# Every other block of the last combination summed by TensorE with diagonal matrices

## The chip, the cores and the metric

The kernel runs on one core of a Trainium2 chip. The metric is the device time of one execution in microseconds (us). The kernel before takes 656.3 us, the median of three executions (654.32 to 657.1). A profile is a further execution, with the time of every instruction.

## The reference

Four layers are applied to x, of shape (4, 256, 256), so to 1024 tokens of 256 channels. Each layer mixes its tokens by a two-sided scan and sends them through experts. The change lies in the last layer, whose end is this, cut to what matters:

```python
shared = silu(gu[:, :I_sh]) * gu[:, I_sh:] @ se_down_w.T
shared = shared * sigmoid(x @ shared_gate_w.T)
probs = softmax(x @ gate_w.T)
weights, sel = top_k(probs, 4)          # 4 of 60 experts for each token
for each expert e:
    acc = acc + cw_e[:, None] * (h_e @ w2_e.T)
out = x + shared + acc
```

So each token's output row is its input row, plus the gated shared expert's row, plus four expert rows, each multiplied by one weight of that token.

## The kernel before, in words

Everything up to the last layer is untouched. In the last layer the (token, expert) pairs are sorted by expert into 91 tiles of 128 rows. `tile_step` of each engine works on the tiles in a software pipeline: TensorE turns the rows (L696), multiplies them by gate and up weights (L709), turns the hidden values (L717) and multiplies by the down weights (L727); ScalarE and VectorE convert and split operands between them; ScalarE copies each result out of PSUM (L978); GpSimd scatters it to `y_out` in DRAM (L1108), where the row for a token's k-th expert stands at 4 * token + k.

Tokens are held in 8 blocks of 128 (`TT` is 8, one token per partition). Block k of the result is `fin[:, k, :]`, 128 partitions by 256 float32 values, in the memory of `yT`. Its base, residual plus shared expert, comes from `sh_token(k)` on TensorE (two turns of the residual, L660, and six matmuls of the shared expert's down projection, L662), `sh_residual(k)` on ScalarE (L935, a copy) and `sh_add(k)` on VectorE (L1451, the gated add). Blocks 0 to 4 of the base are made before the tiles, blocks 5, 6 and 7 (`EARLY` is 5) after them.

When all scatters have landed, SyncE issues eight loads, one a block, of 512 KB each (L421): they bring the four expert rows of each token back as `yk[:, k, c, :]`, c from 0 to 3, with a semaphore `yk_in[k]` for each block. They stand in one queue, in the order of k. VectorE then runs the last combination (L1536): for each block four operations `fin = yk_c * weight_c + fin`, each of which waits for the one before, in the order k = 0 to 7. The weights stand in `small[:, c, k]`, one value per partition. Each time two blocks are ready (`fin_ready`) SyncE stores them to `out` (L425), four stores of 256 KB; the kernel ends when the last one has landed.

```python
for k in range(TT):
    dve.wait_ge(sh_base, k + 1)
    dve.wait_ge(yk_in[k], 16)
    for c in range(K3):
        ins = v.scalar_tensor_tensor(fin[:, k, :], yk[:, k, c, :], small[:, c, k:k + 1], fin[:, k, :],
                                     ALU.mult, ALU.add)
```

VectorE's program has the three `sh_add` of blocks 5 to 7 ahead of this loop. ScalarE's program ends with the three `sh_residual` of blocks 5 to 7, TensorE's with the three `sh_token`. The order on each engine is the order of the program text; there is no planner.

Of the kernel before, what the change touches and what calls it, by code (L numbers as in the profile page):

```python
# [7 lines left out]
P = 128  # L8
# [6 lines left out]
ALU = mybir.AluOpType  # L15
ACT = mybir.ActivationFunctionType
AX = mybir.AxisListType

B, T, C = 4, 256, 256
# [12 lines left out]
E3, K3 = 60, 4  # L32
# [3 lines left out]
MAXTILES = E3 + (K3 * N - E3) // P  # L36
# [8 lines left out]
XTILES = MAXTILES + MAXTILES % 2  # L45
UNITS = 2 * CH3
AHEAD1 = 4
KNOWN = 24
DOWNS = 8
RING2 = 7  # L50
# [14 lines left out]
def build(nc, t):  # L65
    xs = nc.dram_tensor("xs", (XTILES * P, XW), F32, kind="Internal").ap()
    y_out = nc.dram_tensor("y_out", (K3 * N, C), F32, kind="Internal").ap()
    with ExitStack() as ctx:
        def sb(name, shape, dt=F32):
            return ctx.enter_context(nc.sbuf_tensor(name, shape, dt))  # L70

        def sem(name):
            return ctx.enter_context(nc.semaphore(name))
# [15 lines left out]
        ident = sb("ident", [P, P])  # L89
# [47 lines left out]
        small = sb("small", [P, 8, TT])  # L137
# [30 lines left out]
        late = sb("late", [P, 5 * ring_w])  # L168
        late_at = [0]

        def in_late(n):
# [19 lines left out]
        w13 = [slot[:, 0:wide] for slot in slots] + [arena[:, low + 6 * ring_w:low + 6 * ring_w + wide]]  # L191
        w2 = ([slot[0:IH, wide:ring_w] for slot in slots]
              + [arena[0:IH, high + 2 * ring_w:high + 2 * ring_w + 2 * C]])
        xg = arena[:, 0:XRING * XW].rearrange("p (r c) -> p r c", c=XW)
        o3 = scanbuf[:, 0:ORING * C].rearrange("p (r c) -> p r c", c=C)
        yk = arena[:, 0:TT * K3 * C].rearrange("p (k c n) -> p k c n", c=K3, n=C)
        fin = yT[:, :, :].rearrange("p c (k t) -> p (c k) t", t=C)
# [13 lines left out]
        out_bank = [ps_g, ps_u, ps_w, ps_m]  # L211
# [75 lines left out]
        ht_ps, ht_sb, o_ps, o_sb = sem("ht_ps"), sem("ht_sb"), sem("o_ps"), sem("o_sb")  # L287
        yk_in = [sem(f"yk_in{k}") for k in range(TT)]
        fin_ready, out_done = sem("fin_ready"), sem("out_done")

        block = ctx.enter_context(nc.Block())

# [33 lines left out]
        def prod1(q):  # L326
            return early[:, q, :] if q < AHEAD1 else prod_h[:, q % 2, :]

        def quarter(tile, c, h):
            return tile[:, c, h * HALF:(h + 1) * HALF]  # L330
# [8 lines left out]
        def _(sp):  # L339
# [59 lines left out]
            def expert_of(j):  # L399
                return sp.value_load(te_row[0:1, j:j + 1], min_val=0, max_val=E3 - 1)  # L400

            def load_weights(j, e):

                r = j % RING
                if j >= RING:
                    sp.wait_ge(o_ps, j - (RING - 1))
                sp.dma_start(w13[r], t["w13"][bass.ds(e * P, P), :]).then_inc(w_tile[r], 16)  # L407
                sp.dma_start(w2[r][0:EVEN], t["w2"][bass.ds(e * IH, EVEN), :]).then_inc(w_tile[r], 16)  # L408
                sp.dma_start(w2[r][EVEN:IH], t["w2"][bass.ds(e * IH + EVEN, IH - EVEN), :]).then_inc(w_tile[r], 16)  # L409

            for j in range(RING):
                load_weights(j, expert_of(j))
            early_experts = [expert_of(j) for j in range(RING, RING + KNOWN)]
            for j in range(RING, MAXTILES):
                load_weights(j, early_experts[j - RING] if j < RING + KNOWN else expert_of(j))

# [13 lines left out]
        def _(pe):  # L430
            mm = nc.tensor.matmul
# [61 lines left out]
            for q, (e, h) in enumerate(f0.order):  # L493
# [8 lines left out]
                for c in range(KC):  # L502
                    for k in range(KC):
                        last = mm(quarter(ps_acc, c, h), wring[:, e % 2, k * C + c * P:k * C + (c + 1) * P],  # L504
                                  hid0[:, q % 2, k, :], start=False, stop=(k == KC - 1 and e == E - 1))
# [18 lines left out]
            def gate1(q):  # L524
                if q >= 1:
                    pe.wait_ge(f1.g_read, q)
                project(f1, 1, ps_g, 0, q).then_inc(f1.g_done, 1)

            def up1(q):
                if q >= 1:  # L530
                    pe.wait_ge(f1.u_read, q)
                project(f1, 1, ps_u, C, q).then_inc(f1.u_done, 1)

            def spread1(q):
                j, h = f1.order[q]
                spread(f1, q, j + E, h)

            def down1(q):

                j, h = f1.order[q]  # L540
                if h == 0:
                    if j == 0:
                        pe.wait_ge(x_upd, 4)
                    pe.wait_ge(down_in[j % DOWNS], 16 * (j // DOWNS) + 16)
                pe.wait_ge(f1.p_ready, q + 1)
                for c in range(KC):
                    last = mm(quarter(ps_acc, c, h), wdown[:, j % DOWNS, c * P:(c + 1) * P], prod1(q),
                              start=(j == 0), stop=(j == f1.n - 1))
                last.then_inc(f1.h_used, 1)
# [7 lines left out]
            for k in range(2):  # L557
                pe.wait_ge(rank_in, k + 1)
                for place, kind in ((1, 0), (2, 2)):
                    last = mm(ps_m[:, (2 * place + k) * TT * E:(2 * place + k + 1) * TT * E],  # L560
                              tri[:, kind, :], oh[:, k, :, 0:E], start=True, stop=True)
            last.then_inc(rank_done, 1)
            for q in range(2, AHEAD1):
                gate1(q)
# [4 lines left out]
            spread1(0)  # L569
            gate1(AHEAD1)  # L570
            up1(AHEAD1)
            for q in range(1, AHEAD1 + 1):
                spread1(q)
                down1(q - 1)
            for q in range(AHEAD1 + 1, 2 * f1.n):
                gate1(q)
# [57 lines left out]
            for k in range(TT):  # L634
                for c in range(KC):
                    last = nc.tensor.transpose(ps_acc[:, k // 4, (k % 4) * C + c * P:(k % 4) * C + (c + 1) * P],
                                               yT[:, c, k * P:(k + 1) * P], ident[:, :])
# [18 lines left out]
            def sh_token(k):  # L656

                bank = down_bank[k % 4]
                for c in range(KC):
                    nc.tensor.transpose(bank[:, c * P:(c + 1) * P], xT[:, c, k * P:(k + 1) * P], ident[:, :])  # L660
                for j in range(CH3):
                    last = mm(bank[:, C:2 * C], hid3[:, j, k * P:(k + 1) * P], shw[:, j, 2 * C:3 * C],  # L662
                              start=(j == 0), stop=(j == CH3 - 1))
                last.then_inc(sh_down, 1)

            sh_unit(0)
            for k in range(K3):
                pe.wait_ge(rank_in, 3 + k)
                for ps, kind in ((ps_g, 1), (ps_u, 2)):
                    last = mm(ps[:, 0:TT * E3], tri[:, kind, :], oh[:, k, :, :].rearrange("p t e -> p (t e)"),  # L670
                              start=(k == 0), stop=(k == K3 - 1))
# [77 lines left out]
            for k in range(EARLY, TT):  # L749
                if k - EARLY >= 4:  # L750
                    pe.wait_ge(sh_base, k - 3)
                sh_token(k)


        @block.scalar
        def _(act):
            fn = nc.scalar.activation
# [186 lines left out]
            def split_tile(j, r, lap):  # L944

                act.wait_ge(w_tile[r], 48 * lap + 48)
                if not (isinstance(j, int) and j < 2):
                    act.wait_ge(gu_ps, j - 1)
                nc.scalar.copy(w13_hi[:, r % 2, :], w13[r]).then_inc(wt_hi, 1)  # L949
                act.wait_ge(xt_ps, j + 1)  # L950
                nc.scalar.copy(xg_hi[:, r % 2, :], xt_bank[r % 2]).then_inc(xt_sb, 1)  # L951
# [10 lines left out]
            def tile_step(j, r, lap):  # L962

                static = isinstance(j, int)
                if not static or j + 1 < MAXTILES:
                    split_tile(j + 1, (r + 1) % RING, lap + (r + 1) // RING)
                if j % 2 == 0 and j + AHEAD < MAXTILES:
                    load_x(j + AHEAD)
                if not static or j < MAXTILES:
                    act.wait_ge(gu_ps, j + 1)  # L970
                    if not (static and j < 2):
                        act.wait_ge(h_sb, j - 1)
                    fn(sg3[:, r % 2, :], gu_bank[r % 2][:, 0:I1], ACT.Silu).then_inc(sg_sb, 1)
                if not static or 0 <= j - 2 < MAXTILES:
                    act.wait_ge(o_ps, j - 1)
                    if not (static and j - 2 < ORING):
                        act.wait_ge(o_sent[(j - 2) % ORING], 16 * ((j - 2) // ORING))
                    nc.scalar.copy(o3[:, (j - 2) % ORING, :], o_bank[r % 2]).then_inc(o_sb, 1)  # L978
# [5 lines left out]
            split_tile(0, 0, 0)  # L984
            for j in range(MAXTILES + 2):
                tile_step(j, j % RING, j // RING)
            for k in range(EARLY, TT):
                sh_residual(k)

# [125 lines left out]
        def _(dve):  # L1115
            v = nc.vector
# [414 lines left out]
                sh_add(k)  # L1531
            for k in range(TT):
                dve.wait_ge(sh_base, k + 1)
                dve.wait_ge(yk_in[k], 16)
                for c in range(K3):
                    ins = v.scalar_tensor_tensor(fin[:, k, :], yk[:, k, c, :], small[:, c, k:k + 1], fin[:, k, :],  # L1536
                                                 ALU.mult, ALU.add)
                    if c < K3 - 1:
                        link(ins)
                ins.then_inc(fin_ready, 1)  # L1540
# [82 lines left out]
```

## Time and profile before

| | |
|---|---|
| three executions, median (lowest to highest) | 656.3 us (654.32 to 657.1) |
| the profiled execution, its own time | 654.62 us |
| its span in the profile | 652.8 us |
| TensorE busy | 581.3 us (89% of the span) |
| VectorE busy | 487.8 us (75%) |
| ScalarE busy | 270.8 us (41%) |
| GpSimd busy | 295.8 us (45%) |
| mean granted TensorE clock | 0.939 of full |

The span is from the first to the last instruction seen by the profiler; the execution's own time has 1.8 us more around it. Busy shares are means over the whole span. Matmuls overlap each other, so the sum of their durations is not the time that they take.

### The profile page before, as it was taken

To read this page: it belongs to the slowest core of one execution; us is meant where nothing else is said; L and a number is where in the kernel's file an instruction comes from. 1 tells how busy PE (TensorE), PEld (TensorE's weight loads), DVE (VectorE), ACT (ScalarE), POOL (GpSimd) and SP (SyncE) were. 2 spreads that over 40 slices of the span, in tenths; PEclk is the share of its full clock that TensorE was granted. 3 is DMA by queue.
4 is the path that set the end of the run, shared out by engine and by line. 5 is a ranking of instruction groups with operands and counts; after the bars stand their busy time and mean duration, and the time that the engine had idled before them with its cause. 6 is when DMAs were issued, how large, how long until landed. Compare 5 with 4: busy or idle time off the path is not lost. (4 is left out here: it accounts for less than half of the span.)

```text
span 652.8 us, 9434 instructions
## 1 busy us (share of the span) xinstructions
PE 581.3 (89%) x2439; PEld 405.6 (62%) x2452; DVE 487.8 (75%) x972; ACT 270.8 (41%) x546; POOL 295.8 (45%) x246
## 2 busy tenths in 40 slices
PE   3566799998999999999979997999999999999970
PEld 1445344466566666444454446999999998878960
DVE  6998599957799876499968412787888887766727
ACT  4126100154122226422333121777777776666610
POOL 6994122341334330133310774377777775533620
PEclk9767799979999999999989999899999999999995
DMA  8991001130011021100040698599999999999244
GB/s 290 342 341 64 0 33 33 34 96 26 24 49 48 25 81 33 32 16 2 1 146 0 195 324 273 172 327 300 309 301 291 300 308 304 287 281 271 84 142 181
DMA packets 65084, 103.84 MB, mean 159 GB/s; under 512 B 10485, under 2 KB 37306, under 8 KB 64904
## 3 DMA queue, kind: packets, MB, share of 16 engines
q1 hardware_dynamic: 46616, 82.25, 41.3%
q10 hardware_dynamic: 12512, 12.44, 7.0%
q0 software_dynamic: 5904, 8.56, 4.1%
q8 instruction: 21, 0.34, 0.2%
q14 instruction: 31, 0.25, 0.1%
HBM read 81.18 MB, written 29.74 MB: 170 GB/s over the span
## 5 line engine op out<-in xcount | busy, mean ns | idle before, releaser
L1108 POOL DMA_INDIRECT y_out<-scanbuf,arena x91 | 132.2, 1453 | 92.9 <-ACT scanbuf L978 50.6
L1019 POOL TENSOR_TENSOR scanbuf<-scanbuf,now_n 128x256 f32<-128x256 f32 x24 | 22.6, 940 | 133.4 <-DVE scanbuf L1182 133.4
L1503 DVE TENSOR_TENSOR w_lo<-arena,w_hi 128x704 fp32r<-128x704 f32 x61 | 54.4, 893 | 31.1 <-ACT w_hi L949 31.1
L709 PE MATMUL ps_acc<-w_hi,xg_hi 128*128 128x352 f32 x182 | 67.3, 370 | 4.0 <-DVE w_lo L1503 1.7
L709 PE MATMUL ps_acc<-w_hi,xg_lo 128*128 128x352 f32 x182 | 59.5, 327 | 0.0
L709 PE MATMUL ps_acc<-w_lo,xg_hi 128*128 128x352 f32 x182 | 59.2, 325 | 0.0
L504 PE MATMUL ps_acc<-work,wring 128*128 128x512 f32 x128 | 59.1, 607 | 0.1
L1200 DVE RECIPROCAL scanbuf<-scanbuf 128x256 f32<-128x256 f32 x32 | 56.1, 1753 | 1.1
L1171 DVE TENSOR_TENSOR_SCAN scanbuf<-decay,arena 128x256 f32<-128x256 f32 (+1 forms) x64 | 55.8, 912 | 0.2
L794 ACT ACTIVATE scanbuf<-scanbuf,gain 128x510 f32<-128x510 f32 x32 | 22.8, 715 | 72.2 <-DVE scanbuf L1171 72.2
L949 ACT CAST w_hi<-arena 128x704 fp32r<-128x704 f32 x61 | 47.7, 782 | 8.6 <-DMA arena<-in_w 5.8
L1182 DVE TENSOR_TENSOR_SCAN scanbuf<-decay,scanbuf 128x256 f32<-128x256 f32 x64 | 44.4, 735 | 7.6 <-ACT scanbuf L794 7.6
L1102 POOL DMA_INDIRECT xs<-arena,slot_i x32 | 31.7, 989 | 29.1 <-DVE slot_i L1484 18.0
L831 ACT ACTIVATE work<-ps_g 128x512 f32<-128x512 f32 x22 | 13.2, 599 | 67.9 <-PE ps_g L520 67.9
L504 PEld LDWEIGHTS ps_acc<-work,wring 128*128 128x128 f32 x128 | 24.9, 196 | 25.4 <-issue 24.5
L709 PEld LDWEIGHTS ps_acc<-w_hi,xg_hi 128*128 128x128 f32 x182 | 34.8, 191 | 7.2 <-DVE w_lo L1503 6.6
L1503 DVE TENSOR_TENSOR w_lo<-late,w_hi 128x704 fp32r<-128x704 f32 x30 | 26.8, 895 | 16.5 <-ACT w_hi L949 16.5
L696 PE MATMUL ps_acc<-ident,arena 128*128 128x128 f32 x182 | 35.3, 277 | 4.0 <-DMA arena<-xs 4.0
L1506 DVE TENSOR_TENSOR xg_lo<-ps_acc,xg_hi 128x256 fp32r<-128x256 f32 x91 | 38.0, 418 | 0.3 <-ACT xg_hi L951 0.3
L1045 POOL TENSOR_TENSOR w_lo<-wring,w_hi 128x512 fp32r<-128x512 f32 x11 | 14.0, 1274 | 49.3 <-ACT w_hi L818 49.3
L709 PEld LDWEIGHTS ps_acc<-w_lo,xg_hi 128*128 128x128 f32 x182 | 35.2, 193 | 0.0
L1026 POOL TENSOR_SCALAR arena<-arena,wu 128x1024 f32<-128x1024 f32 x8 | 32.4, 4048 | 5.7 <-DMA arena<-in_kvT 5.1
(227 smaller groups left out, 1350.9 us busy)
## 6 DMA issues: line engine op xcount, KB each, us to landing
arena<-in_w SPq DMA_DIRECT2D x61, 352.0 KB
xs<-zrow SPq DMA_DIRECT2D x4, 3036.0 KB, 23.1
arena<-xs ACTq DMA_DIRECT2D x46, 264.0 KB, 8.5
late<-in_w SPq DMA_DIRECT2D x30, 352.0 KB
arena<-in_w SPq DMA_DIRECT2D x61, 160.0 KB
late<-in_w SPq DMA_DIRECT2D x30, 160.0 KB
wring<-in_w_l SPq DMA_DIRECT2D x17, 256.0 KB, 2.7
arena<-y_out SPq DMA_DIRECT2D x8, 512.0 KB, 6.4
```

The source lines that it names most:

```text
L504: last = mm(quarter(ps_acc, c, h), wring[:, e % 2, k * C + c * P:k * C + (c + 1) * P], hid0[:, q % 2, k, :], start=False, stop=(k == KC - ...
L696: last = nc.tensor.transpose(xt_bank[r % 2][:, c * P:(c + 1) * P], xg[:, j % XRING, c * P:(c + 1) * P], ident[:, :])
L709: last = mm(gu_bank[r % 2], x, w, start=(c == 0 and n == 0), stop=(c == KC - 1 and n == 2))
L949: nc.scalar.copy(w13_hi[:, r % 2, :], w13[r]).then_inc(wt_hi, 1)
L1026: ins = nc.gpsimd.tensor_scalar(euk[:, l, c], kv[:, c], wu[:, 1, l, c:c + 1], 30.0, ALU.add, ALU.min)
L1102: nc.gpsimd.indirect_dma_start(xs, bass.IndirectOffsetOnAxis(ap=slot_i[:, k * TT + n:k * TT + n + 1], axis=0), y_ext[:, b, n, :], None).th ...
L1108: nc.gpsimd.indirect_dma_start(y_out, bass.IndirectOffsetOnAxis(ap=xg[:, j % XRING, C:C + 1].bitcast(I32), axis=0), o3[:, j % ORING, :], N ...
L1171: v.tensor_tensor_scan(fwd[:, par, side, :], dec, seg(src, s), 0.0, ALU.mult, ALU.add).then_inc(fwd_step, 1)
L1182: v.tensor_tensor_scan(both[:, par, side, ::-1], dec, fwd[:, par, side, ::-1], 0.0, ALU.mult, ALU.add).then_inc(back_step, 1)
L1200: v.reciprocal(rden[:, par, :], rden[:, par, :]).then_inc(m_step, 1)
L1503: v.tensor_tensor(w13_lo[:, r % 2, :], w13[r], w13_hi[:, r % 2, :].bitcast(F32), ALU.subtract).then_inc(wt_lo, 1)
L1506: v.tensor_tensor(xg_lo[:, r % 2, :], xt_bank[r % 2], xg_hi[:, r % 2, :].bitcast(F32), ALU.subtract).then_inc(xt_lo, 1)
```

## The change

The combination of the blocks 1, 3, 5 and 7 (`ON_PE`) moves from VectorE to TensorE. ScalarE makes 16 diagonal matrices, four for each of these blocks, by copying the identity matrix with the token's weight as the scale of each partition. They lie in `late`, where expert weights of tiles stood. TensorE multiplies each by the expert row block and accumulates the four products in one PSUM bank of its own (`out_bank[n]`). VectorE adds that sum to `fin` with one operation. Blocks 0, 2, 4 and 6 are combined as before. ScalarE's copies stand after its last tile and ahead of its three `sh_residual`; TensorE's 16 matmuls stand at the end of its program, after the three `sh_token`.

```diff
+ON_PE = [1, 3, 5, 7]
...
+        diag = late[:, 0:len(ON_PE) * K3 * P].rearrange("p (n q) -> p n q", q=P)
...
+        diag_ready, part_ready = sem("diag_ready"), sem("part_ready")
...
@@ tensor @@
                 sh_token(k)
+            pe.wait_ge(o_sb, MAXTILES)
+            for n, k in enumerate(ON_PE):
+                pe.wait_ge(diag_ready, K3 * (n + 1))
+                pe.wait_ge(yk_in[k], 16)
+                for c in range(K3):
+                    last = mm(out_bank[n][:, 0:C], diag[:, n * K3 + c, :], yk[:, k, c, :],
+                              start=(c == 0), stop=(c == K3 - 1))
+                last.then_inc(part_ready, 1)
@@ scalar @@
             for j in range(MAXTILES + 2):
                 tile_step(j, j % RING, j // RING)
+            for n, k in enumerate(ON_PE):
+                for c in range(K3):
+                    fn(diag[:, n * K3 + c, :], ident[:, :], ACT.Copy, scale=small[:, c, k:k + 1]).then_inc(diag_ready, 1)
             for k in range(EARLY, TT):
                 sh_residual(k)
@@ vector @@
             for k in range(TT):
                 dve.wait_ge(sh_base, k + 1)
+                if k in ON_PE:
+                    n = ON_PE.index(k)
+                    dve.wait_ge(part_ready, n + 1)
+                    v.tensor_tensor(fin[:, k, :], fin[:, k, :], out_bank[n][:, 0:C], ALU.add).then_inc(fin_ready, 1)
+                    continue
                 dve.wait_ge(yk_in[k], 16)
```

## Rows read from the trace of the kernel before

**Rows 1.** The timeline from 624 us on: start, duration, engine, instructions merged.

```profile
625.24 0.37 ACT L978 COPY scanbuf<-ps_w 128x256 f32<-128x256 f32 x1 [1.51 <-PE ps_w L727]
...
628.61 5.03 SPq L421 DMA_DIRECT2D arena<-y_out  x8
...
630.86 0.37 ACT L935 COPY yT<-ps_acc 128x256 f32<-128x256 f32 x1 [2.44 <-PE ps_acc L662]
...
633.67 0.37 ACT L935 COPY yT<-ps_acc 128x256 f32<-128x256 f32 x1 [2.44 <-PE ps_acc L662]
634.08 0.48 DVE L1451 SCALAR_TENSOR_TENSOR yT<-ps_acc,gates,yT 128x256 f32<-128x256 f32 x1 [2.33 <-ACT yT L935]
634.48 15.75 DVE L1536 SCALAR_TENSOR_TENSOR yT<-arena,small,yT 128x256 f32<-128x256 f32 x32
638.50 12.12 SPq L425 DMA_DIRECT2D out<-yT  x4
```

**Rows 2.** The chain that ended last, in order of time: start, duration, what.

```profile
631.04 2.61 PE ps_acc L662 x12
...
634.48 0.49 DVE yT L1536
...
636.03 0.03 DVE yT L1536
636.06 0.37 issue
636.43 0.49 DVE yT L1536
...
649.74 0.48 DVE yT L1536
```

**Rows 3.** The timeline of VectorE in a tile.

```profile
602.67 0.42 DVE L1506 TENSOR_TENSOR xg_lo<-ps_acc,xg_hi 128x256 fp32r<-128x256 f32 x1
603.00 0.33 DVE L1518 TENSOR_TENSOR h<-sg,ps_acc 128x176 f32<-128x176 f32 x1
```

**Rows 4.** ScalarE's instructions by form: count, busy us, mean ns.

```profile
L973 ACT ACTIVATE sg<-ps_acc 128x176 f32<-128x176 f32 x91 | 28.9, 318 | 8.7 <-PE ps_acc L709 3.4
L794 ACT ACTIVATE scanbuf<-scanbuf,gain 128x510 f32<-128x510 f32 x32 | 22.8, 715 | 72.2 <-DVE scanbuf L1171 72.2
...
L973 ACT ACT_TABLE_LOAD x1 | 1.3, 1283 | 0.0
...
L917 ACT ACTIVATE gates<-lg 128x8 f32<-128x8 f32 x1 | 0.2, 223 | 4.9 <-DVE lg L1436 4.9
```

**Rows 5.** The loads of blocks 1, 3, 5, 6, 7: start of issue.

```profile
629.01 1.37 SPq L421 DMA_DIRECT2D arena<-y_out  x1
...
630.89 0.43 SPq L421 DMA_DIRECT2D arena<-y_out  x1
...
631.84 0.65 SPq L421 DMA_DIRECT2D arena<-y_out  x1
...
632.54 0.56 SPq L421 DMA_DIRECT2D arena<-y_out  x1
...
633.15 0.49 SPq L421 DMA_DIRECT2D arena<-y_out  x1
```

**Rows 6.** The same five loads: KB, us from issue to landing.

```profile
arena<-y_out SPq DMA_DIRECT2D x1, 512.0 KB, 5.3
...
arena<-y_out SPq DMA_DIRECT2D x1, 512.0 KB, 6.0
...
arena<-y_out SPq DMA_DIRECT2D x1, 512.0 KB, 7.6
...
arena<-y_out SPq DMA_DIRECT2D x1, 512.0 KB, 8.2
...
arena<-y_out SPq DMA_DIRECT2D x1, 512.0 KB, 8.9
```

**Rows 7.** The stores (L425): DMA to landing, of the first and of all four.

```profile
DMA to landing us min/median/max: 4.3/4.3/4.3
...
DMA to landing us min/median/max: 2.1/2.1/4.3
```

**Rows 8.** Stretches: busy us (x) of PE, PEld, DVE, ACT, POOL; clock, DMA share, GB/s.

```profile
24.00:32.00 8.00, 5.22 (x12) 3.70 (x13) 7.74 (x11) 1.32 (x2) 7.83 (x5) 0.50 1.09 341
...
637.60:638.60 1.00, 0.00 (x0) 0.00 (x0) 0.96 (x3) 0.00 (x0) 0.00 (x0) 0.71 1.00 410
638.60:639.60 1.00, 0.00 (x0) 0.00 (x0) 0.93 (x3) 0.00 (x0) 0.00 (x0) 0.50 1.05 430
...
647.00:648.00 1.00, 0.00 (x0) 0.00 (x0) 0.93 (x3) 0.00 (x0) 0.00 (x0) 0.50 0.75 254
```

**Rows 9.** The timeline of TensorE at 24 us, the same tile form at granted clock 0.50.

```profile
25.96 1.06 PE L475 MATMUL ps_g<-arena,ident 128*128 x2
26.82 1.06 PE L475 MATMUL ps_g<-scanbuf,ident 128*128 128x256 f32 x2
```

## The prediction

> **What bounds the kernel now.** The change touches only the end, so I read the end. First the timeline from 624 us on [rows 1]: the last result of the tiles leaves ScalarE at 625.24 + 0.37 = 625.61 us, TensorE makes the last three blocks of the base, and from 634.48 us VectorE alone works, in 32 operations of L1536. Then the chain of waits [rows 2]: after TensorE's last run of twelve matmuls, to 633.65 us, it passes over one copy of ScalarE and then through VectorE to the last operation, which ends at 649.74 + 0.48 = 650.22. Nothing but VectorE stands in this chain between 634.48 and 650.22: these 15.74 us are bound by VectorE. What follows, 652.8 - 650.22 = 2.58 us, is the last store, which lands 2.1 us after its issue [rows 7], and the end of the program.
>
> The reader is to see that the loads do not set the pace now. A landing is the start of the issue plus the time to landing [rows 5, 6]: block 1 at 629.01 + 5.3 = 634.3, block 3 at 636.9, block 5 at 639.4, block 6 at 640.7, block 7 at 633.15 + 8.9 = 642.05. VectorE now starts block 7 only at 634.48 + 7 x 1.96 = 648.2.
>
> **What VectorE loses and gains.** One block costs 636.43 - 634.48 = 1.95 us [rows 2]; over the whole loop it is 15.74 / 8 = 1.97. Four blocks lose this. Each gets one add of 128x256 with a PSUM operand instead. The same shape and kind of operand is L1506: 0.42 us long, with the next unlinked operation starting 603.00 - 602.67 = 0.33 us after it [rows 3]. So two blocks take 1.95 + 0.33 = 2.28 us in place of 3.91. Without any wait VectorE would start block 2 at 636.77, block 4 at 639.05, block 6 at 641.34 and the add of block 7 at 643.29, and end at 643.71. That is 6.5 us before 650.22, the most that the change can give while VectorE starts at 634.48.
>
> **ScalarE's 16 copies.** They start at 625.6 us, where ScalarE was idle until TensorE's token block [rows 1]. They are pushed ahead of the residual copies of blocks 5, 6 and 7; only the last of these, at 633.67, is on the chain, and TensorE waits for none of them, as their banks differ. So 8.0 us are free for 16 copies, 0.50 us each. No row has a 128x128 copy with a pointer scale. The nearest rows [rows 4] are the same operation on 510 elements, 715 ns, and activations of 176 elements at 318 ns and of 8 elements at 223 ns. The bounds are 223 ns (16 x 0.223 = 3.6 us, done at 629.2) and 715 ns (11.4 us, done at 637.0). I take 0.35 us, near the 176-element row with a little for the pointer: 5.6 us, done at 631.2. That is hidden: the residual copy of block 5 slips from 628.05 to about 631.2, behind nothing that anyone waits for yet, and blocks 6 and 7 stay nearly where they are. Nor do I expect a table load: the silu of L973 and the copies of L978 alternate through 91 tiles with one load in all [rows 4]. One load of 1.28 us would be hidden too.
>
> Trainium skill, "ScalarE: Activation LUTs", What ACT_TABLE_LOAD costs: an ACTIVATE takes 186 ns plus 0.833 ns an element, some 93 ns more for a pointer operand, and those back to back overlap by about 93 ns. The trace agrees for 510 elements, where this gives 704 and the row says 715 [rows 4]. By it a copy would be an estimated 293 ns apart from the next, 4.7 us in all instead of my 5.6, and the sum would not move.
>
> **TensorE's 16 matmuls.** They have the form of L662, 128x128 stationary and 128x256 moving in float32: 2.61 / 12 = 0.217 us each at full clock [rows 2]. At half clock the two rows of L475 start 0.86 us apart with two matmuls each, so 0.43 us each, and a run of two ends 1.06 us after its start, 0.2 us of drain [rows 9]. Four matmuls therefore take 0.87 + 0.2 = 1.1 us at full clock and 1.7 + 0.2 = 1.9 us at half.
>
> TensorE is free at 633.65, so each part is started by its load. Part 1 starts at 634.3 and is ready at 635.4; VectorE wants it at 636.43. Part 3 starts at 636.9 and is ready at 638.0 or 638.8; it is wanted at 638.72. Part 5 starts at 639.4 and is ready at 640.5 or 641.35; wanted at 641.0. Part 7 starts at 642.05 and is ready at 643.15 or 643.95; wanted at 643.3. At full clock VectorE never waits, at half clock it waits for parts 5 and 7.
>
> Which clock? The granted clock is 1.00 up to about 638 us, four us after TensorE stopped, and 0.50 from there on [rows 8]. With the change TensorE works in bursts of 0.9 us every 2.6 us. In a stretch where it was busy 5.22 of 8 us, at half clock, it was granted 0.50 all through [rows 8]. I take half clock for parts 5 and 7.
>
> **The sum.** At half clock part 7 is ready at 643.95; with 0.1 us for the two handoffs (from the load to TensorE, from TensorE to VectorE) the last add starts at 644.05 and ends at 644.5. Saved: 650.22 - 644.5 = 5.7 us, that is 6.5 for VectorE's own work less 0.8 for waiting on part 7.
>
> **The stores.** The pairs are now ready at about 636.9, 639.1, 641.8 and 644.5, so three stores are issued before the loads have drained, where there was one. Before, the first was issued at 638.50 and took 4.3 us, to 642.8, where the others took 2.1 [rows 1, 7]: it stood behind the loads and landed 0.75 us after them. A store alone moves its 256 KB in 1 us, as the stretch from 647 shows [rows 8]. So three of them behind the loads would end between 642.8 + 1 and 642.8 + 2 = 644.8 us, about when the last is issued at 644.6. I take nothing for this; the bound is 2.1 us for each of the two stores more, 642.8 + 4.2 = 647.0, and so 2.4 us on the last store. Should stores and loads share the engines instead, the loads of blocks 6 and 7 slip by what 512 KB take at 410 to 430 GB/s [rows 8], 1.25 us at most.
>
> Trainium skill, "DMA: Bandwidth & Descriptors", Queues, rings and completion order: each engine takes its descriptors in ring order, and loads and stores of SyncE stand in the same rings. By this rule the stores stay behind the loads, and the first store's 4.3 us agree with it.
>
> Span: 652.8 - 5.7 = 647.1 us, its own time 654.62 - 5.7 = 648.9. The profiled execution was 1.7 us below the median of the three runs, so I forecast 656.3 - 5.7 = 650.6 us for the median.
>
> **The rivals.** (A) My forecast, the last part at half clock: 650.6 us, chance 0.50. (B) The clock stays full, or the parts come in time all the same, and VectorE's own 6.5 us are saved: 649.8 us, chance 0.18. For it: the clock held for four us of idleness, and now the idle stretches are shorter. (C) The DMA engines take some back: loads held up by the early stores, or the last store behind them, 1.2 to 2.4 us less saved: 651.8 to 653.0, chance 0.18. (D) The copies of ScalarE are late: at 0.715 us they end at 637.0, the three residual copies and gated adds behind them end near 638.5, VectorE starts 4.1 us later but then waits for nothing; 6.5 - 4.1 = 2.4 us saved, 653.9 us, chance 0.06. (E) Slower than before: the same place, with a higher price. VectorE needs 9.2 us after it starts, and starts 1.5 us after the last copy, so the gain is gone once the copies end later than 650.2 - 10.7 = 639.5, at 0.87 us each. A table load with each copy, 1.28 + 0.35 = 1.63 us, would end them at 651.7, and the kernel would be 12 us slower, 668.5. Against it: the one load in 91 tiles. Chance 0.03. (F) It does not do what it says: the end is bound by something else than VectorE, and the time stays at 656. Against it: all loads have landed 8 us before the last operation. Chance 0.05, in which I put a shift of other parts of the kernel.
>
> **How the numbers follow.** 0.5% is 3.3 us, about what a measurement of this kernel tells from no change, as its three runs lie 2.8 us apart. Faster than 653.0: A, B, nearly all of C: 0.86. Within 0.5%: D, the rest of C, most of F: 0.10. Slower: E and a little of F: 0.04. The range goes from 648.0 (B, less the spread of the runs) to 653.1 (the far end of C); it leaves out D, E, F and the outer spread of B.
>
> **What would show it.** Right: L1536 with 16 operations, four adds of 0.42 us in a new line; two blocks 2.3 us apart; four groups of four matmuls, each started by its load; 16 copies between 625.6 and 632 of about 0.35 us; VectorE still starting near 634.5; granted clock 0.50 before part 7 and an idle stretch of 0.4 to 0.8 us ahead of the last add; the last store landing 2.1 us after its issue. Wrong: a start of the combination later than 635 (ScalarE), loads of blocks 6 and 7 that land after 642.5 or a last store above 2.5 us (DMA), matmuls above 0.45 us apart, or adds above 0.6 us.

## The result, and the profile after

Twenty executions of each kernel give 651.27 us (647.43 to 655.85) with the change and 656.03 us (652.76 to 659.93) without, a ratio of 0.9934 with a 95% interval of 0.9915 to 0.9952. By the ratio that is 4.3 us less, with 3.1 to 5.6 as the interval; the two medians are 4.8 us apart.

Single executions of the changed kernel lie up to 8.4 us apart, and much of that comes from ahead of the change: the last tile's copy starts anywhere from 623 to 630 us in the fourteen profiles of this study. So I compare tails. The tail is the time from the start of ScalarE's copy of the last tile's result (L978, L989 with the change) to the end of the span. The profile gives the span to 0.1 us, so a tail is good to about 0.05 us. Before it is 652.8 - 625.24 = 27.56 us [rows 1], after it is 649.3 - 626.88 = 22.42 us: 5.14 us less.

The page's first rows after the change: TensorE 5.0 us more busy time, VectorE 4.5 us less.

```profile
PE 586.3 (90%) x2471; PEld 408.1 (63%) x2484; DVE 483.3 (74%) x960; ACT 275.2 (42%) x562; POOL 292.5 (45%) x246
```

The timeline after the change, from the last tile on (answers to [rows 1]):

```profile
626.88 0.37 ACT L989 COPY scanbuf<-ps_w 128x256 f32<-128x256 f32 x1 [1.51 <-PE ps_w L730]
...
627.15 4.78 ACT L1000 ACTIVATE late<-ident,small 128x128 f32<-128x128 f32 x16
...
630.25 5.09 SPq L424 DMA_DIRECT2D arena<-y_out  x8
631.83 0.36 ACT L946 COPY yT<-ps_acc 128x256 f32<-128x256 f32 x1
...
635.72 0.48 DVE L1465 SCALAR_TENSOR_TENSOR yT<-ps_acc,gates,yT 128x256 f32<-128x256 f32 x1 [2.33 <-ACT yT L946]
636.12 2.04 DVE L1555 SCALAR_TENSOR_TENSOR yT<-arena,small,yT 128x256 f32<-128x256 f32 x4
...
636.55 1.96 PE L761 MATMUL ps_g<-arena,late 128*128 128x256 f32 x8 [1.27 <-DMA arena<-y_out]
638.62 0.42 DVE L1551 TENSOR_TENSOR yT<-yT,ps_g 128x256 f32<-128x256 f32 x1 [0.47 <-PE ps_g L761]
...
639.04 1.97 PE L761 MATMUL ps_u<-arena,late 128*128 128x256 f32 x8 [0.52 <-DMA arena<-y_out]
639.07 8.07 SPq L428 DMA_DIRECT2D out<-yT  x4
641.11 0.42 DVE L1551 TENSOR_TENSOR yT<-yT,ps_u 128x256 f32<-128x256 f32 x1
...
643.66 0.42 DVE L1551 TENSOR_TENSOR yT<-yT,ps_w 128x256 f32<-128x256 f32 x1 [0.17 <-PE ps_w L761]
644.00 2.04 DVE L1555 SCALAR_TENSOR_TENSOR yT<-arena,small,yT 128x256 f32<-128x256 f32 x4
...
644.25 1.97 PE L761 MATMUL ps_m<-arena,late 128*128 128x256 f32 x8 [0.70 <-DMA arena<-y_out]
646.32 0.42 DVE L1551 TENSOR_TENSOR yT<-yT,ps_m 128x256 f32<-128x256 f32 x1 [0.29 <-PE ps_m L761]
```

Call TensorE's sum of one block a part. Every part is released by a load. Look at the count: a part is four matmul calls in the program and eight instructions in the trace. VectorE starts 9.24 us into the tail as before, and waits ahead of three of its four adds, 0.47, 0.17 and 0.29 us. It is no longer the bound. The chain that ended last (answers to [rows 2]) now goes from the scatter of the last tile over SyncE's eight load issues and the last load to TensorE and one add:

```profile
628.07 2.06 DMA y_out<-scanbuf,arena
...
631.12 1.32 SPq L424
...
634.60 9.51 DMA arena<-y_out
644.12 0.14 issue
644.25 1.98 PE ps_m L761 x8
...
646.32 0.42 DVE yT L1551
```

By stretches (answers to [rows 8]) the granted clock stays at 1.00, full speed, where before it fell to 0.50 at 638 us:

```profile
636.00:638.00 2.00, 1.45 (x7) 1.33 (x8) 1.89 (x5) 0.00 (x0) 0.00 (x0) 1.00 1.01 393
638.00:640.00 2.00, 1.48 (x8) 1.00 (x7) 1.46 (x5) 0.00 (x0) 0.00 (x0) 1.00 1.03 416
640.00:642.00 2.00, 1.42 (x7) 0.97 (x6) 1.82 (x5) 0.00 (x0) 0.00 (x0) 1.00 1.00 385
642.00:644.00 2.00, 1.55 (x8) 1.02 (x6) 1.76 (x5) 0.00 (x0) 0.00 (x0) 1.00 0.97 360
```

### The profile page after: what moved, and what is told of

Its sections match the earlier page's. It is cut to its first block and busy times, and to the rows that moved or that the text cites. A ratio compares the mean times of both kernels' runs of the same rounds, so it can differ in the third digit from the quotient of the medians.

```text
span 649.3 us, 9506 instructions
## 1 busy us (share of the span) xinstructions
PE 586.3 (90%) x2471; PEld 408.1 (63%) x2484; DVE 483.3 (74%) x960; ACT 275.2 (42%) x562; POOL 292.5 (45%) x246
## 5 line engine op out<-in xcount | busy, mean ns | idle before, releaser
L1122 POOL DMA_INDIRECT y_out<-scanbuf,arena x91 | 129.2, 1420 | 101.5 <-ACT scanbuf L989 61.5
L507 PE MATMUL ps_acc<-work,wring 128*128 128x512 f32 x128 | 57.4, 592 | 0.1
L1517 DVE TENSOR_TENSOR w_lo<-late,w_hi 128x704 fp32r<-128x704 f32 x30 | 26.8, 894 | 17.2 <-ACT w_hi L960 17.2
L712 PEld LDWEIGHTS ps_acc<-w_hi,xg_lo 128*128 128x128 f32 x182 | 34.9, 192 | 0.0
```

The source lines that it names most:

```text
L712: last = mm(gu_bank[r % 2], x, w, start=(c == 0 and n == 0), stop=(c == KC - 1 and n == 2))
L1122: nc.gpsimd.indirect_dma_start(y_out, bass.IndirectOffsetOnAxis(ap=xg[:, j % XRING, C:C + 1].bitcast(I32), axis=0), o3[:, j % ORING, :], N ...
L1517: v.tensor_tensor(w13_lo[:, r % 2, :], w13[r], w13_hi[:, r % 2, :].bitcast(F32), ALU.subtract).then_inc(wt_lo, 1)
```

## The experiments

Each ran once, `halves` six times. Times named "into the tail" count from the start of the last tile's copy. The theory after the first reading was: the end is the landing of load 7, plus TensorE's part 7, plus one add, plus the last store. The rival: VectorE's own work still sets it. This table puts all profiles side by side; its last column is the tail less the landing of load 7. "Packet at" is the start of the half microsecond in which a packet of the instruction queue stands; it is taken up under before_again and before_third.

| kernel | load 7 lands | packet at | tail | tail - landing |
|---|---|---|---|---|
| before | 16.81 | 3.5 | 27.56 | 10.75 |
| before_again | 15.74 | none | 27.56 | 11.82 |
| before_third | 17.50 | 3.5 | 27.62 | 10.12 |
| with the change | 17.22 | 4.0 | 22.42 | 5.20 |
| again | 17.70 | 3.5 | 22.88 | 5.18 |
| last_twice | 18.18 | 3.5 | 25.09 | 6.91 |
| only7 | 16.01 | 17.0 | 25.96 | 9.95 |
| evens | 17.81 | 3.5 | 23.73 | 5.92 |
| stores_late | 17.24 | 11.5 | 22.41 | 5.17 |
| two_queues | 17.16 | 12.0 | 22.42 | 5.26 |
| split_load | 17.75 | 11.5 | 23.85 | 6.10 |
| copies_twice | 17.58 | 3.5 | 23.01 | 5.43 |
| early_start | 18.92 | 3.5 | 24.28 | 5.36 |
| halves | 17.79 | 3.5 | 22.14 | 4.35 |

The kernel before has the same tail however its loads land; the changed one has nearly the same last column, 5.20 and 5.18. That points to what sets the end of each: VectorE's work before the change, the last load and what follows it after.

**again.** No edit.

> The changed kernel once more, for the spread of its tail. The tail is the time from the start of ScalarE's copy of the last tile's result to the end of the span: 652.8 - 625.24 = 27.56 us before the change, 649.3 - 626.88 = 22.42 us with it, 5.1 us less. Both theories expect 22.4, within 0.4 us, and the load of block 7 landed 17.2 us into the tail (it was 16.8 before the change).

Measured: tail 22.88, load 7 at 17.70. The change saves 4.7 to 5.1 us of the tail, and the difference between its two profiles is that of the load.

**last_twice.** Part 7 doubled.

```diff
-                for c in range(K3):
+                for c in list(range(K3)) * (2 if k == 7 else 1):
```

> The four matmuls of block 7 are issued twice, the second four overwrite the first. Theory (the end is set by the last load, then TensorE's last part, then one add): the part takes 8 passes of 0.217 us more, 3.7 instead of 1.96 us, and the tail grows by 1.7 us to 24.1. Rival (VectorE's own work sets the end): part 7 has slack, the tail stays at 22.4 to 22.8.

Measured: part 7 took 3.69 us, the add waited for it, and tail minus landing grew from 5.2 to 6.9, by the 1.7 us of the eight instructions more. The tail, 25.1, is 1 us over the theory's number because load 7 landed 1 us later than in the first profile. VectorE's own work does not set the end here. The same profile shows something else: the clock fell 0.3 us after the first part began, and that part took 3.46 us.

```profile
635.88 3.46 PE L761 MATMUL ps_g<-arena,late 128*128 128x256 f32 x8 [1.97 <-DMA arena<-y_out]
639.13 2.13 PE L761 MATMUL ps_u<-arena,late 128*128 128x256 f32 x8
...
643.80 3.69 PE L761 MATMUL ps_m<-arena,late 128*128 128x256 f32 x16 [0.77 <-DMA arena<-y_out]
...
647.60 0.42 DVE L1551 TENSOR_TENSOR yT<-yT,ps_m 128x256 f32<-128x256 f32 x1 [1.20 <-PE ps_m L761]
```

**only7.** One part alone.

```diff
-ON_PE = [1, 3, 5, 7]
+ON_PE = [7]
```

> Only block 7 is summed by TensorE, so TensorE is idle from its last token block until load 7 lands. VectorE does seven blocks and one add: it starts 9.24 us into the tail, works 7 x 1.96 + 0.42 us, and the tail is 25.9 us under both theories. What is asked is the clock. Theory (the three earlier parts kept the granted clock at 1.00): it falls to 0.50 here ahead of part 7, whose eight passes then take 8 x 0.43 + 0.2 = 3.6 us. Rival (the clock has nothing to do with the earlier parts): 1.00 and 1.96 us.

Measured: tail 25.96, as computed, and part 7 at half clock, 3.53 us:

```profile
638.00:640.00 2.00, 0.00 (x0) 0.00 (x0) 1.89 (x5) 0.00 (x0) 0.00 (x0) 0.97 1.03 422
640.00:642.00 2.00, 0.00 (x0) 0.00 (x0) 1.89 (x5) 0.00 (x0) 0.00 (x0) 0.50 1.02 414
...
643.54 3.53 PE L761 MATMUL ps_g<-arena,late 128*128 128x256 f32 x8 [7.70 <-DMA arena<-y_out]
```

So the three earlier parts kept the clock up for the fourth in the two profiles of the changed kernel, where part 7 costs 1.97 us instead of 3.53. They don't always: see split_load.

**evens.** `ON_PE = [0, 2, 4, 6]`, so VectorE combines the last block to land.

> Blocks 0, 2, 4, 6 on TensorE, so the last block to land is combined by VectorE with four operations (1.97 us) in place of part 7 and its add (1.98 + 0.42 + handoffs 0.2 = 2.6 us). Theory that only the last load and what follows it count: 0.6 us shorter, tail 21.8. Rival (with the first part to wait for, 10.6 us into the tail, VectorE's own work becomes the bound): add, block 1, add, block 3, add, block 5, add, block 7 from 10.6 on are 4 x 2.3 + 0.5 = 9.7 us, end at 20.3, tail 22.9.

Measured: 23.73, longer than both. Load 6 landed 16.57 us into the tail, then follow part 6, its add, and VectorE's four operations for block 7 in one row: 16.57 + 0.13 + 1.97 + 0.10 + 0.34 + 2.04 = 21.15 us, the end of the work:

```profile
642.77 1.97 PE L761 MATMUL ps_m<-arena,late 128*128 128x256 f32 x8 [0.63 <-DMA arena<-y_out]
644.84 0.42 DVE L1551 TENSOR_TENSOR yT<-yT,ps_m 128x256 f32<-128x256 f32 x1 [0.21 <-PE ps_m L761]
645.18 2.04 DVE L1555 SCALAR_TENSOR_TENSOR yT<-arena,small,yT 128x256 f32<-128x256 f32 x4
```

Neither number was right; the chain runs over load 6. VectorE's in-order program makes block 7 wait for block 6.

**stores_late.** One wait more on SyncE, ahead of the stores.

```diff
+            sp.wait_ge(yk_in[TT - 1], 16)
             for k in range(0, TT, 2):
                 sp.wait_ge(fin_ready, k + 2)
```

> SyncE issues no store before load 7 has landed, all else as in the changed kernel. With the change two stores are issued before load 7 lands. Theory (loads go ahead of later stores, the spread of load 7, 17.2 and 17.7 us into the tail, comes from slow issues among the loads): load 7 lands at 16.0 plus the stalls of its issues, as before, and the tail stays at its landing plus 5.2 us or is up to 1 us longer, since three stores are crowded at the end. Rival (early stores take bandwidth from the last loads): load 7 lands 0.5 us or more earlier with the same stalls, up to 1.2 us.

Measured: load 7 at 17.24, tail 22.41, so no gain. But its issues had no stall (0.58 us at most), and still two pauses of 2.0 us lay between landings, where 1.3 is the rule. My account of the loads, bytes plus stalls of issues, was not complete. The stretches of 1 us ahead of the landing of load 7, which are 14.0 to 17.0 us into this tail, show the state of the transfers (the last two columns are the busy share of the 16 DMA engines and GB/s):

```profile
642.99:643.99 1.00, 0.14 (x1) 0.18 (x2) 0.96 (x3) 0.00 (x0) 0.00 (x0) 1.00 1.03 422
643.99:644.99 1.00, 1.00 (x5) 0.88 (x6) 0.93 (x3) 0.00 (x0) 0.00 (x0) 1.00 0.34 135
644.99:645.99 1.00, 0.82 (x4) 0.38 (x2) 0.16 (x2) 0.00 (x0) 0.00 (x0) 1.00 0.05 20
```

No store had been issued yet, and from 644.99 on load 7 was the only load left. A share of 0.05 is less than the work of one engine in 16. So the load was late because little of it was behind, and not for want of bandwidth at its end; why that little was behind stays open.

**two_queues.** The odd blocks' loads moved to ScalarE's queue.

```diff
-            for k in range(TT):
+            for k in range(0, TT, 2):
                 sp.dma_start(yk[:, k, ...], back[:, k, :]).then_inc(yk_in[k], 16)
@@ scalar, after the 16 copies @@
+            for n in range(ORING):
+                act.wait_ge(o_sent[n], 16 * len(range(n, MAXTILES, ORING)))
+            for k in range(1, TT, 2):
+                act.dma_start(yk[:, k, ...], back[:, k, :]).then_inc(yk_in[k], 16)
```

> Loads of blocks 1, 3, 5, 7 are issued by ScalarE after its 16 copies, those of 0, 2, 4, 6 by SyncE. Theory (the end is the landing of the last load plus 5.2 us, and the landing is the bytes at 410 GB/s plus stalls of single issues): the two queues issue in parallel and load 7 lands 16.0 to 17.0 us into the tail, tail 21.2 to 22.2. Rival (the bandwidth alone decides, and the early blocks only come in another order): load 7 at 17.2 to 17.7, tail 22.4 to 22.9 or more, since block 1 now comes later.

Measured: all issues done 5.6 us into the tail instead of 8.5, yet load 7 at 17.16, tail 22.42. Ending all issues 2.9 us earlier did not bring the last load in.

**split_load.** The load of block 7 in two halves with a semaphore each; TensorE waits for the second ahead of its third product.

```diff
-            for k in range(TT):
+            for k in range(TT - 1):
...
+            sp.dma_start(yk[:, 7, 0:2, :]..., back[:, 7, 0:2 * C]).then_inc(yk_in[7], 16)
+            sp.dma_start(yk[:, 7, 2:4, :]..., back[:, 7, 2 * C:4 * C]).then_inc(yk_half, 16)
```

> The load of block 7 is two loads of 256 KB, and TensorE starts the first two products when the first half is there. Theory (end = last landing, part, add): after the second half only four passes are left, 0.87 + 0.25 us instead of 1.98, and the tail is the last landing plus 4.3 us instead of 5.2. Rival (a ninth issue and smaller packets cost as much as they give): the last half lands 0.5 us or more later and the tail stays at 22.4 to 22.9.

Measured: 23.85 us, worse. A pause of 2.8 us between loads 3 and 4 left TensorE idle for 2.1 us, the clock fell 1.3 us after part 5 had begun, part 5 took 2.55 and part 7 3.04 us:

```profile
644.00:646.00 2.00, 1.71 (x7) 1.52 (x8) 0.97 (x2) 0.00 (x0) 0.00 (x0) 0.88 0.94 338
646.00:648.00 2.00, 2.00 (x6) 1.56 (x6) 1.01 (x3) 0.00 (x0) 0.00 (x0) 0.50 0.07 23
```

Whether the split gives anything at full clock stays open.

**copies_twice.** Each diagonal made twice, once into unused columns of `late`.

```diff
                 for c in range(K3):
+                    fn(late[:, (16 + n * K3 + c) * P:...], ident[:, :], ACT.Copy, scale=small[:, c, k:k + 1])
                     fn(diag[:, n * K3 + c, :], ...)
```

> Each of ScalarE's 16 copies is made twice, once into unused space. 32 copies of 0.30 us end 9.9 us into the tail instead of 5.1, so the residual copy of block 7 slips from 8.4 to about 10.5 and VectorE starts the combination at 11.2 instead of 9.2. Theory (the last load sets the end): VectorE has 1 us of waits to give up, so of the 2.0 us later start 0.5 us or less reach the end, tail 22.4 to 23.4. Rival (VectorE's work sets the end): the whole 2 us, tail 24.4 or more.

Measured: VectorE started 11.19 us into the tail, 1.95 later, waited for no part, and the tail less the landing grew by 0.2 us.

```profile
641.56 1.97 PE L761 MATMUL ps_m<-arena,late 128*128 128x256 f32 x8 [0.84 <-DMA arena<-y_out]
643.80 0.41 DVE L1552 TENSOR_TENSOR yT<-yT,ps_m 128x256 f32<-128x256 f32 x1
```

Part 7 was ready at 643.53 and VectorE came to its add at 643.80, so here VectorE was the later one, by about 0.2 us. In this profile some 1.7 us of the later start were free. The last add began 20.01 us into the tail, where it began at 19.44 with the change; so against a load that lands at 17.22 an estimated 1.4 us would be.

**early_start.** The gated add of block 7 moved behind the combination of block 0.

```diff
-            for k in range(EARLY, TT):
+            for k in range(EARLY, TT - 1):
                 sh_add(k)
             for k in range(TT):
+                if k == 1:
+                    sh_add(TT - 1)
```

> The changed kernel with one thing moved: VectorE combines block 0 before the gated add of block 7, so it starts when load 0 has landed, about 7 us into the tail instead of 9.24. Theory (the last load and what follows it set the end): the tail stays at landing of load 7 plus 5.2 us, 22.4 to 23.0. Rival (VectorE's work sets the end): up to 2 us shorter, 20.5 to 21.

Measured: VectorE started 7.23 us into the tail, 2 us earlier, and the tail was 24.28, longer, with load 7 at 18.92; the last column, 5.36, is that of the changed kernel within 0.2. The earlier start gave nothing here: load 1 landed 3.7 us after load 0, and VectorE waited 3.80 us for the first part.

**halves.** Blocks 1 to 7: two products on TensorE, two on VectorE, and one add; with early_start's order.

```diff
+ON_PE = [1, 2, 3, 4, 5, 6, 7]
+PEC = 2
@@ tensor @@
+                if n >= 4:
+                    pe.wait_ge(fin_ready, k - 3)
+                for c in range(PEC):
+                    last = mm(out_bank[n % 4][:, 0:C], diag[:, n * PEC + c, :], yk[:, k, c, :], ...)
@@ vector @@
+                for c in range(PEC if k in ON_PE else 0, K3):
                     ins = v.scalar_tensor_tensor(...)
...
+                if k in ON_PE:
+                    dve.wait_ge(part_ready, n + 1)
+                    ins = v.tensor_tensor(fin[:, k, :], fin[:, k, :], out_bank[n % 4][:, 0:C], ALU.add)
```

> Every block from 1 to 7 is shared: TensorE sums rows 0 and 1, VectorE does rows 2 and 3 meanwhile, then adds TensorE's sum. VectorE starts early as in early_start. Theory: after load 7 follow two operations of VectorE beside four passes of TensorE (1.0 to 1.2 us), and one add of 0.42 us, in all 1.6 us instead of 2.6, if VectorE keeps up (a block costs it 1.4 us, the loads come each 1.3 us). Tail 21.4 to 22.2, so 0.4 to 1.0 us less than the changed kernel, and 5.4 to 6.1 us less than the kernel before, ratio about 0.991. Rival (VectorE, with 8 x 1.4 us of work after load 0 and linked operations, becomes the bound): tail 22.4 or more.

Measured: what follows load 7 shrank from 5.2 to 4.35 us, by 0.85 where the theory gave 1.0, and the tail is 22.14 with a load that landed at 17.79. Its last block:

```profile
647.68 1.10 PE L764 MATMUL ps_w<-arena,late 128*128 128x256 f32 x4 [0.76 <-issue]
647.68 1.00 DVE L1555 SCALAR_TENSOR_TENSOR yT<-arena,small,yT 128x256 f32<-128x256 f32 x2
648.89 0.42 DVE L1563 TENSOR_TENSOR yT<-yT,ps_w 128x256 f32<-128x256 f32 x1 [0.20 <-PE ps_w L764]
```

Six executions gave 650.87 us (645.56 to 653.71) beside 656.65 for eleven of before, a ratio of 0.9889 (0.9845 to 0.9933). The interval overlaps that of the change, so by times it is no proven winner over it; by the last column it is 0.85 us ahead.

**before_again and before_third.** The kernel before, to see whether its loads pause too.

> The kernel before once more. Both theories expect its tail at 27.56 us within 0.1, since VectorE's 32 operations set it and start at the same point (9.24 us into the tail). The landing of load 7 may lie anywhere from 16.0 to 18.2 us without changing it. If the pauses between the landings are no work of the change, they are seen here too (a gap of about 2 us or more between two landings, where 1.3 us is the rule).

> The kernel before a third time, for the landing of load 7, which was 16.8 and 15.7 us into the tail before the change and 16.0 with block 7 alone on TensorE, but 17.2 to 18.9 in ten profiles of kernels with more work on TensorE. If one packet of the instruction queue, seen 3.5 to 4 us into the tail in the profile of before and in seven of those ten, is what holds the loads up: load 7 lands at 15.7 to 16.0 without such a packet in this stretch and at 16.8 or later with one. If the change itself holds them up: 15.7 to 16.8 whatever the packet does. The tail is 27.56 us either way.

Measured: tails of 27.56 and 27.62 with load 7 at 15.74 and 17.50. The difference is one packet of the instruction queue, 0.02 MB. In the half microsecond from 3.5 us into the tail on, before_third has it and before_again does not:

```profile
q8 instruction: 1, 0.02, 16.9%
```

In the twelve profiles with such a packet ahead of the last landing, load 7 landed at 16.8 to 18.9 us; in the two without, at 15.7 and 16.0. The packet's 16.9% of 16 engines in half a microsecond are 1.35 us of one engine, of the order of the delay. Where it came at 3.5 to 4.0 us, one load issue beside it took 1.2 to 1.7 us instead of 0.43; where it came at 11.5 in stores_late and split_load, the next landings had a gap of 2.0 and 2.8 us. But not each pause has a packet before it: the first of the two in stores_late, from 8.2 to 10.2 us, ended ahead of its packet. before_third shows that a load 7 as late as 17.5 does not need the change. Whether the change adds something is open: with a packet it landed at 16.8 and 17.5 before, and at 17.2 to 18.9 in the ten other profiles. That the packet is a cause was not shown by making or removing it; load 7 was late with it and early without it in fourteen of fourteen.

## Why the prediction was right or wrong

The direction, the place and nearly the size were right: 650.6 us forecast for the median, 651.27 measured; 5.7 us forecast, 4.3 (3.1 to 5.6) by the ratio of the times, 4.8 by their medians and 5.1 and 4.7 by the two tails. Two steps inside it were wrong and cancelled, so the closeness of the number is in part luck.

- *VectorE bounds the tail before, the loads don't*: right; three tails of 27.6 us with loads from 15.7 to 17.5.
- *A pair of blocks in 2.28 us instead of 3.91, adds of 0.42*: right. In `copies_twice`, where VectorE never waits, two blocks take 2.29 us.
- *ScalarE's 16 copies, 0.35 us each, hidden, no table load*: right in kind; 4.78 us for 16, 0.30 each and 392 ns long. The Trainium skill, "ScalarE: Activation LUTs", What ACT_TABLE_LOAD costs, has the figures from which the prediction estimated 293 ns from copy to copy. The trace agrees with them: 16 copies took 4.78 us, the last of them 0.39. `copies_twice` shows 1.4 to 1.7 us of room. Rivals D and E fall.
- *Four matmuls take 1.1 us at full clock*: wrong. I divided the chain's row of twelve by twelve calls, but a token block has six down-projection calls: each float32 call is two instructions. A part is eight instructions, 8 x 0.217 + 0.25 = 1.98 us at full clock. The program text beside the count in [rows 2] would have shown it: x12 for six calls.
- *Half clock for parts 5 and 7*: wrong in this profile and in `again`; the clock stayed at 1.00. Eight instructions at half clock take 3.5 us (only7). Had only the count been right, the forecast gain would have been 1.6 us smaller; had only the clock been right, VectorE would never have waited and it would have been 6.5 us. The forecast of 1.9 us for the part was the right number from two errors. The second leans on the first: I compared bursts of 0.9 us in 2.6 with a busy stretch that had half clock, and the bursts were 2.0 us in 2.5. Whether the shorter bursts would have lost the clock, no run shows.
- *The part's end plus handoffs*: the last add ended 19.86 us into the tail where I had 19.26. Of the 0.6 us, 0.4 is load 7 (17.22 instead of 16.81), the rest handoffs (0.14 us from load to TensorE, 0.09 from TensorE to VectorE) and 0.08 of the part.
- *Stores and loads don't disturb each other*: right as far as tried. The last store landed 2.1 us after its issue in every profile, and holding the stores back did not bring load 7 in. The first store was issued 12.2 us into the tail and landed at 17.2, with load 7. Rival C forecast 1.2 to 2.4 us less saved, where the tails show 0.6 and 1.0 less; 0.4 and 0.9 of that is a later load 7, which came as late with the stores held back. Its upper end was a slip besides: 2.4 us is from the last store's issue to its landing at 647.0, and as a store takes 2.1 us anyway, 0.3 us of it would be a loss.
- *Rival B* (VectorE's own 6.5 us) had the clock right but not the time: three of the four adds still waited for their part of 1.97 us, and the tail was 22.4 us, where the full 6.5 us would have left 21.1.

## What to carry to other kernels

When an engine that bounds a tail is relieved, look up what will end last then, here the last load, and count from its landing: only the work behind it still pays, and sharing the last block between two engines shortened that by 0.85 us where an earlier start gave nothing. Check the count of a profile row against the calls in the program before dividing by it. And when the new bound is a transfer, take its landing from several profiles: one showed 15.7, another 17.5 for the same kernel.

## What the runs showed that I had not expected

- The clock of TensorE in bursts. With parts of 2 us in each 2.5 us it stayed at 2.4 GHz (1.00). It fell to 1.2 GHz (0.50) in only7, before part 7. It also fell in last_twice, 0.3 us after the first matmul behind 2.0 us without one (first part 3.46 us), in early_start, 1.4 us after the first behind 2.5 us (2.41 and 3.07 us for two parts), and in split_load, 1.3 us after the first behind 2.1 us, while in `again` it stayed full through 1.8 us. The length of the idle stretch alone does not tell when: in before the clock was still full 4.4 us after TensorE's last matmul, in before_third it fell 2.6 us after it. A pause of the loads can thus cost twice: it makes a part late and then slower, by 0.4 to 1.5 us. How often that happens in the plain executions was not measured.
- An instruction packet among large loads goes with a delay of the last one by 0.8 us or more, though it is 0.02 MB beside 4.2 MB.
- A load can be late while the DMA engines are nearly idle: their busy share was 0.05 in the microsecond before load 7 landed in stores_late. A mean busy share says nothing of the one transfer that is waited for.
